# A two-layer transformer kernel on one core: its first stage with token blocks loaded first, square roots on ScalarE, and the last turn's routing in two halves

**Profile.** How to read it: one execution, slowest core, us unless ns; L and a number is a source line. 1 busy time by engine, 2 the same in 40 slices (tenths; PEclk the granted TensorE clock), 3 DMA queues, 4 the chain that set the end, 5 groups by cost and what they waited for, 6 DMA issues and landing times.

```text
span 503.4 us, 9510 instructions
## 1 busy us (share of the span) xinstructions
PE 410.2 (81%) x2592; PEld 335.0 (67%) x2592; DVE 365.2 (73%) x1481; ACT 333.4 (66%) x620; POOL 333.3 (66%) x266
## 2 busy tenths in 40 slices
PE   3868898735999954977868889999999999999876
PEld 2656777514998844876646667767677677777665
DVE  4648695511243323888699999999999999999991
ACT  2441424123343513666468999999999999999995
POOL 6315777770555550000049999999999999999995
PEclk9997898776999995577689999999999999999999
DMA  7983220211576616000000000000000000000000
GB/s 218 346 226 119 66 64 23 86 37 49 161 216 192 189 42 167 1 12 1 1 12 10 22 11 15 16 21 21 21 10 21 10 21 21 21 16 16 10 12 23
DMA packets 46515, 32.02 MB, mean 64 GB/s; under 512 B 4155, under 2 KB 42651, under 8 KB 46491
## 3 DMA queue, kind: packets, MB, share of 16 engines
q1 hardware_dynamic: 42635, 25.01, 17.5%
q0 software_dynamic: 2624, 6.43, 3.5%
q10 hardware_dynamic: 1232, 0.31, 0.3%
HBM read 19.02 MB, written 10.62 MB: 59 GB/s over the span
## 4 chain that ended last, share of the span: by engine, by line
POOL 33%; PE 16%; issue 12%; DVE 9%; ACT 6%; DMA 2%; POOLq 1%; ACTq 0%; DVEq 0%; SPq 0%
POOL arena_sb L489 19%; POOL arena_sb L481 11%; PE banks L945 6%; PE banks L955 5%; DVE picked_sb L1477 5%; ACT sc_sb L660 2%; ACT arena_sb L730 1%; DVE xh_sb L1402 1%; POOL slot_rows L441 1%; PE banks L1000 1%; PE banks L1009 1%; PE banks L938 1%; PE banks L990 1%; DVE cmax_sb L1374 1%; DVE sc_sb L1372 1%
## 5 line engine op out<-in xcount | busy, mean ns | idle before, releaser
L489 POOL TENSOR_TENSOR arena_sb<-arena_sb,picked_sb 128x1096 f32<-128x1096 f32 (+1 forms) x46 | 151.9, 3333 | 10.1 <-DVE picked_sb L1477 10.1
L481 POOL TENSOR_TENSOR arena_sb<-near_sb,sim_y_sb 128x1024 f32<-128x1024 f32 (+1 forms) x32 | 74.2, 2343 | 69.0 <-DVE near_sb L1442 69.0
L1477 DVE SCALAR_TENSOR_TENSOR picked_sb<-arena_sb,best_sb,banks 128x548 f32<-128x548 f32 x128 | 90.3, 777 | 0.2 <-POOL arena_sb L481 0.2
L730 ACT ACTIVATE arena_sb<-arena_sb,bsum_sb 128x548 f32<-128x548 f32 x124 | 83.0, 742 | 8.4 <-DVE bsum_sb L1485 7.5
L1089 PEld LDWEIGHTS banks<-ident_sb,arena_sb 128*128 128x128 f32 x496 | 56.3, 150 | 24.8 <-issue 16.2
L722 ACT ACTIVATE arena_sb<-arena_sb 128x2192 f32<-128x2192 f32 x32 | 65.5, 2048 | 0.2
L1089 PE MATMUL banks<-ident_sb,arena_sb 128*128 128x128 f32 x496 | 60.3, 275 | 5.0 <-DVE arena_sb L1490 5.0
L475 POOL DMA_INDIRECT token_rows<-arena_sb,token_of_sb x32 | 30.8, 962 | 36.3 <-DVE arena_sb L1329 27.9
L1054 PEld LDWEIGHTS banks<-xt_sb,w_up_t_sb 128*128 128x128 f32 x256 | 32.8, 200 | 19.5 <-ACT w_t_sb L519 17.6
L1320 DVE TENSOR_SCALAR arena_sb<-banks 128x512 f32<-128x512 f32 x16 | 11.1, 691 | 45.3 <-PE banks L945 45.3
L1079 PE MATMUL banks<-w_down_t_sb,h_sb 128*128 128x128 f32 x256 | 35.7, 285 | 8.9 <-DVE x_all_sb L1496 8.9
(11 more groups left out here) (177 smaller groups left out, 848.0 us busy)
## 6 DMA issues: line engine op xcount, KB each, us to landing
w_sb<-w SPq DMA_DIRECT2D x32, 256.0 KB, 3.3
slot_rows<-arena_sb POOLq DMA_DIRECT2D x4, 528.0 KB, 8.7
arena_sb<-slot_rows SPq DMA_DIRECT2D x16, 132.0 KB, 2.3
x_all_sb<-x SPq DMA_DIRECT2D x8, 256.0 KB, 3.3
token_rows<-x_all_sb SPq DMA_DIRECT2D x8, 256.0 KB
x_all_sb<-token_rows SPq DMA_DIRECT2D x8, 256.0 KB, 4.9
xt_sb<-x_t_sb SPq DMA_DIRECT2D x32, 64.0 KB, 1.8
out<-x_all_sb SPq DMA_DIRECT2D x32, 64.0 KB, 1.5
```

Source lines behind the costliest of these rows:

```text
L481: pool.tensor_tensor(vv[p][:, 0:n, 0:DENSE].rearrange("p h (i j) -> p h i j", i=XI), near[p][:, 0:n, TOP:2 * TOP].unsqueeze(3).broadcast_t ...
L489: pool.tensor_tensor(pp[p][:, heads, :], pp[p][:, heads, :], picked[p][:, heads, :], ALU.mult).then_inc(weighed, 1)
L730: ins = act.activation(pp[p][:, h, :], pp[p][:, h, :], ACT.Silu, scale=bsum[p][:, h:h + 1])
L1477: ins = dve.scalar_tensor_tensor(out=picked[p][:, h, :], in0=vv[p][:, h, 0:WIDE], scalar=best[p][:, h, TOP - 1:TOP], in1=scores_of(p), op0 ...
```

**Starting point.**

| what | us |
|---|---|
| median of 3 runs | 508.42 |
| the 3 runs | 508.42, 506.26, 510.72 |
| the profiled execution: its time | 505.18 |
| the profiled execution: its span in the trace | 503.4 |
| mean granted clock of TensorE in it | 0.908 of full speed |
| first stage, until PE begins on the experts' slots | 118.67 |
| busy in the span: PE, DVE, ACT, POOL | 410.2, 365.2, 333.4, 333.3 |

**Computes.**

```python
x = x + _L0_xattn_ref(_layernorm(x), ctx_1024, Wq, bq, Wk, bk, Wv, bv, Wo, bo, 16)  # 16 heads, 4 keys each
x = x + _L0_ffn_ref(_layernorm(x), Wg, w1, w2)                                      # 16 experts, one for each token
x = x + _L1_xattn_ref(_layernorm(x), ctx_1024, ctx_1024)                            # causal
x = x + _L1_ffn_ref(_layernorm(x), W_up, W_down, W_q, keys, down_embed, up_embed)   # dense + product keys
```

```python
gate = softmax(xr @ Wg); idx = argmax(gate); gates_s = gate[idx]
onehot = one_hot(idx, E)
loc = sum((cumsum(onehot, axis=0) - 1) * onehot, axis=1)   # how many earlier tokens chose this expert
valid = loc < C                                            # C = 256 rows for each expert
dispatched = zeros((E, C + 1, d)).at[idx, min(loc, C)].set(xr)
```

**Patch.** Three things are changed, all in the first stage.

1. SP's queue: the blocks of all four turns stand at its head, ahead of all weights. The rule that a block waits for the one of the turn before in its half stays.
2. Both roots are made on ScalarE as exp(-0.5 ln(v + eps)), two activations each, with the table set that holds both loaded once at the start (the load that stood ahead of the second attention is dropped). POOL keeps only the two operations of the shift (`shifts1`, `shifts2`). DVE's `choice_shift` of a turn moves behind the next turn's first `shift` and waits for the root alone.
3. The last turn's routing is decided in two halves of 4 tiles. Half 0 uses PSUM bank 7 and is decided as soon as its own logits are there; half 1 uses bank 0. The row numbers of both halves are made by DVE in four operations (`rows` on DVE), and POOL scatters half 0 and then half 1. The running count of turn 3 is no longer made.

The core of the diff:

```diff
             def load_blocks(i):
                 for p in two:
-                    sp.wait_ge(x_in[p], 16 + 32 * i)
-                    sp.dma_start(x_all[:, bass.ds(i * TT + p * BT, BT), 0:D],
-                                 x_rows[:, bass.ds(i * TT + p * BT, BT), :]).then_inc(x_in[p], 16)
-                    sp.dma_start(ctx_t[:, bass.ds(i * TT + p * BT, BT), :],
-                                 a["ctx_t"][:, bass.ds(i * TT + p * BT, BT), :]).then_inc(x_in[p], 16)
-
-            load_blocks(0)
-            load_blocks(1)
+                    blk = slice(i * TT + p * BT, i * TT + p * BT + BT)
+                    if i:
+                        sp.wait_ge(x_in[p], 16 + 32 * i)
+                    sp.dma_start(x_all[:, blk, 0:D], x_rows[:, blk, :]).then_inc(x_in[p], 16)
+                    sp.dma_start(ctx_t[:, blk, :], a["ctx_t"][:, blk, :]).then_inc(x_in[p], 16)
+
+            for i in range(NI):
+                load_blocks(i)
 
...
-            def roots1(i):
-                pool.wait_ge(stat1_ready, 2 * i + 2)
+            def shifts1(i):
+                pool.wait_ge(root1_ready, i + 1)
                 if i:
                     pool.wait_ge(xn_ready, 2 * i)
-                step(pool.tensor_scalar(ve[:, :], mv[:, :, 1], EPS, None, ALU.add))
-                step(pool.tensor_tensor(rstd[:, :], ve[:, :], minus_half[:, :], ALU.pow))
                 step(pool.tensor_tensor(nb[:, :], mv[:, :, 0], rstd[:, :], ALU.mult))
                 pool.tensor_scalar(nb[:, :], nb[:, :], -1.0, None, ALU.mult).then_inc(rstd1_ready, 1)
 
-            def roots2(i):
-                tiles = slice(i * TT, i * TT + TT)
-                pool.wait_ge(stat2_ready, 2 * i + 2)
-                step(pool.tensor_scalar(ve2[:, :], mv2[:, :, 1], EPS, None, ALU.add))
-                step(pool.tensor_tensor(x_all[:, tiles, AT_RSTD], ve2[:, :], minus_half[:, :], ALU.pow))
-                step(pool.tensor_tensor(ve2[:, :], mv2[:, :, 0], x_all[:, tiles, AT_RSTD], ALU.mult))
-                pool.tensor_scalar(x_all[:, tiles, AT_SHIFT], ve2[:, :], -1.0, None, ALU.mult).then_inc(rstd2_ready, 1)
+            def shifts2(i, half):
+                of = half or slice(0, TT)
+                tiles = slice(i * TT + of.start, i * TT + of.stop)
+                pool.wait_ge(root2_ready, part(i, half))
+                step(pool.tensor_tensor(ve2[:, of], mv2[:, of, 0], x_all[:, tiles, AT_RSTD], ALU.mult))
+                pool.tensor_scalar(x_all[:, tiles, AT_SHIFT], ve2[:, of], -1.0, None, ALU.mult).then_inc(rstd2_ready, 1)
 
...
-            def scatters(i, p):
-                pool.wait_ge(gate_ready, i + 1)
-                hold(pool, rows_ready, i + 1)
+            def scatters(i, p, half=None):
+                pool.wait_ge(gate_ready, part(i, half))
+                pool.wait_ge(rstd2_ready, part(i, half))
+                hold(pool, rows_ready, part(i, half))
                 for t in range(p * BT, p * BT + BT):
...
-            roots1(1)
-            for i in range(NI):
-                roots2(i)
+            shifts1(1)
+            for i in range(NI - 1):
                 counts(i)
+                shifts2(i, None)
                 rows(i)
                 if i == 0:
                     pool.wait_ge(zeroed, 64)
                 scatters(i, 0)
                 if i + 2 < NI:
-                    roots1(i + 2)
+                    shifts1(i + 2)
                 scatters(i, 1)
+            for p in two:
+                shifts2(NI - 1, TT_HALVES[p])
+                scatters(NI - 1, p, TT_HALVES[p])
...
+            step = Steps(act, act_steps)
+
+            def roots1(i):
+                act.wait_ge(stat1_ready, 2 * i + 2)
+                step(act.activation(ve[:, :], mv[:, :, 1], ACT.Ln, bias=eps1[:, 0:1]))
+                if i:
+                    act.wait_ge(rstd1_ready, i)
+                act.activation(rstd[:, :], ve[:, :], ACT.Exp, scale=-0.5).then_inc(root1_ready, 1)
+
+            def roots2(i, half=None):
+                of = half or slice(0, TT)
+                act.wait_ge(stat2_ready, 2 * i + of.stop // BT)
+                step(act.activation(ve3[:, of], mv2[:, of, 1], ACT.Ln, bias=eps1[:, 0:1]))
+                act.activation(x_all[:, i * TT + of.start:i * TT + of.stop, AT_RSTD], ve3[:, of], ACT.Exp, scale=-0.5
+                               ).then_inc(root2_ready, 1)
...
+                if more:
+                    roots1(i + 1)
                 probabilities_out(i, 1)
...
+                else:
+                    roots2(i, TT_HALVES[0])
                 attended_out(i, 1)
...
-
+                    roots2(i)
+
+            act.wait_ge(consts, 1)
+            roots1(0)
             normalised(0, 0)
...
-            choice_exps(NI - 1)
+            choice_exps(NI - 1, TT_HALVES[0])
+            roots2(NI - 1, TT_HALVES[1])
+            choice_exps(NI - 1, TT_HALVES[1])
             for n, (lo, hi) in enumerate(pieces):
...
+                half = TT_HALVES[p] if i == NI - 1 else None
+                if half:
+                    pe.wait_ge(u_ready, NB)
+                for t in range(BT):
+                    ins = pe.matmul(routing(half)[:, (p * BT + t) * NE:(p * BT + t + 1) * NE], xh_t[p][:, t, :], wg_c[:, :],
                                     start=True, stop=True)
...
+            def places(i, half=None):
+                of = half or slice(0, TT)
+                o = routing(half)[:, 256:256 + of.stop * NE]
+                pe.wait_ge(oh_ready, part(i, half))
+                pe.matmul(o[:, of.start * NE:], before[:, :], onehot[:, of, :], start=True, stop=False)
+                for t in range(of.stop - 1):
+                    after = max(t + 1, of.start)
+                    left = of.stop - after
+                    pe.matmul(o[:, after * NE:].rearrange("p (b e) -> p b e", b=left), ones_bf[:, :],
                               onehot[:, t:t + 1, :].broadcast_to([P, left, NE]), start=False, stop=False)
                 if i:
                     pe.wait_ge(carry_ready, i)
-                pe.matmul(o.rearrange("p (b e) -> p b e", b=TT), ones_bf[:, :],
-                          carry[:, :].unsqueeze(1).broadcast_to([P, TT, NE]), start=False, stop=True).then_inc(loc_mm, 1)
+                left = of.stop - of.start
+                pe.matmul(o[:, of.start * NE:].rearrange("p (b e) -> p b e", b=left), ones_bf[:, :],
+                          carry[:, :].unsqueeze(1).broadcast_to([P, left, NE]), start=False, stop=True).then_inc(loc_mm, 1)
...
+                else:
+                    places(i, TT_HALVES[0])
                 logits(i, 1)
...
+            places(NI - 1, TT_HALVES[1])
             for n, (lo, hi) in enumerate(pieces):
...
+            def choices(i, half=None):
+                of = half or slice(0, TT)
+                n = of.stop - of.start
+                lg = routing(half)[:, of.start * NE:of.stop * NE].rearrange("p (b e) -> p b e", b=n)
+                numbers = expert_less[:, :].unsqueeze(1).broadcast_to([P, n, NE])
+                dve.wait_ge(lg_mm, 2 * i + of.stop // BT)
                 if i:
...
+                    dve.wait_ge(lshift_ready, i)
+                step(dve.tensor_reduce(lmax[:, of], lg, AXX, ALU.max))
+                step(dve.tensor_tensor(logit[:, of, :], lg, lmax[:, of].unsqueeze(2).broadcast_to([P, n, NE]), ALU.subtract))
...
+            def choice_shift(i, half=None):
+                of = half or slice(0, TT)
+                n = of.stop - of.start
+                dve.wait_ge(root2_ready, part(i, half))
+                if i:
+                    dve.wait_ge(gate_ready, i)
+                dve.tensor_tensor(lexp[:, of, :], logit[:, of, :],
+                                  x_all[:, i * TT + of.start:i * TT + of.stop, AT_RSTD].unsqueeze(2).broadcast_to([P, n, NE]),
                                   ALU.mult).then_inc(lshift_ready, 1)
...
+            def rows(i, of):
+                tiles = slice(i * TT + of.start, i * TT + of.stop)
+                step(dve.scalar_tensor_tensor(out=row_f[:, of], in0=e_less[:, of], scalar=float(CAP), in1=token_number[:, tiles],
+                                              op0=ALU.mult, op1=ALU.subtract))
+                dve.wait_ge(loc_ready, part(i, of))
+                step(dve.tensor_tensor(row_f[:, of], row_f[:, of], loc[:, of], ALU.add))
+                step(dve.scalar_tensor_tensor(out=row_f[:, of], in0=loc[:, of], scalar=float(CAP), in1=row_f[:, of],
+                                              op0=ALU.is_lt, op1=ALU.mult))
+                for p in two:
+                    dve.wait_ge(scattered[i % 2][p], 16 * BT * (i // 2))
+                dve.tensor_tensor(scatter_row[i % 2][:, of], row_f[:, of], dump_row[:, tiles], ALU.add).then_inc(rows_ready, 1)
+
...
                 shift(i, 0)
                 if j is not None:
+                    choice_shift(j)
                     locations(j)
...
                     keys_values(i + 1, 1)
+                if not more:
```

(16 more changed lines are left out.)

85 lines of the change are left out of this document (36 added, 49 removed).

**Forecast.** The prediction took the bound to be POOL's last scatter ahead of the experts, delayed by four stalls; 1.5 + 7.0 + 0.4 + 5.0 + 4.0 = 17.9 us off the median 508.42 gave 490.5 us, range 487 to 497.

**After the run.** Change in run time: -3.8%.

| | median, us | runs from to | profiled execution | its span | granted clock |
|---|---|---|---|---|---|
| before | 508.56 (4 runs) | 506.26 to 510.72 | 505.18 | 503.4 | 0.908 |
| changed | 488.19 (4 runs) | 486.89 to 488.90 | 488.88 | 487.1 | 0.905 |

The ratio is 0.9616, with a 95% interval of 0.9585 to 0.9647. Forecast were 490.5 us and a range of 487 to 497.

A forecast was written before the change was run, and what follows sets the result against it.

The forecast's parts named there:

- The blocks at the head: End of turn 0: DVE's 6.96 us wait for turn 2's blocks goes, 7.0 us, plus 0.4 from turn 1's faster clock.
- Turns 1 and 2: ACT normalises sooner without POOL's root, `choice_shift` leaves the way of `shift`, scores may run faster: 5.0 us, 4.1 to 5.8.
- 0.8 us each more: Scores in turns 1 and 2 may run at turn 0's speed, 0.8 us gained each; the clock may miss once.
- The start: First root and shift ahead of ACT's first normalisation take 1.2 us instead of 2.74: 1.5 us earlier, 1.2 to 1.6.
- The last turn: Deciding in halves issues the last scatter 22.5 us behind `shift` instead of 26.5: 4.0 us, 1.9 to 4.4.
- the 6.5 us for half 0's logits: In the last turn half 0's logits are there 6.5 us behind `shift`, its row numbers at 11.5.
- The sum: All terms of the first stage together: 17.9 us gained, from 12.7 to 19.7.
- From the slots to the end: From PE's start on the slots to the kernel's end: 384.7 us, as before.
- The signs: Trace marks expected: last scatter near 95, slots near 101, `shift`s some 18 us apart; wrong if POOL idles or the rest lengthens.
- The head of the queue doesn't do it: Rival, 5%: blocks still land late, at 36 us, DVE waits again; 10.5 us gained, 497.9 us.
- Slower: Rival, 2%: POOL's descriptors take longer beside a denser DVE; at 0.95 us more each, 513 us.
- The low end: Rival, 17%: clock stays low in the turns, last decisions late, some load wait left; 12.7 us gained, 495.7 us.

The follow-up runs named there:

- loads_only: The kernel before with only the token blocks of all turns moved to the head of SP's load queue; 501.87 us, ratio 0.9872; run again, 502.71 us.
- part B: The part of the change that makes both roots on ACT and puts `choice_shift` behind the next turn's `shift`; built alone it measured 500.44 us, ratio 0.9847.
- filler: The changed kernel plus four matmuls without use in PE's idle time ahead of the last turn's transposes; 486.25 us, ratio 0.9579.
- roots_only: The changed kernel with the loads of turns 2 and 3 back behind the weights and the last turn's routing in one piece; 500.44 us, ratio 0.9847.
- loads_last: The changed kernel with only the loads of turns 2 and 3 back behind the weights; 500.96 us, ratio 0.9865.
- zero_late: As loads_last, but POOL fills the zero tile and issues the four zeroing DMAs behind the shifts of turn 1; 497.08 us, ratio 0.9776.
- after: The changed kernel itself, all three parts together, against the kernel before; 488.19 us, ratio 0.9616; run again unchanged, 486.82 us.
- early: The changed kernel with POOL's shift for the next turn's block put behind two scatters instead of four; 485.75 us, ratio 0.9560.
- best: As early, with the last turn's shift column made by DVE in one 128x4 operation per half instead of by POOL; 483.61 us, ratio 0.9522.
- no_halves: The changed kernel with the last turn's routing in one piece and its row numbers made by POOL; 490.31 us, ratio 0.9638.
- rows_pool: The changed kernel with the row numbers of both halves made by POOL's seven operations instead of DVE's four; 490.56 us, ratio 0.9651.

**Why the prediction was right.**

**The blocks at the head, 7.0 + 0.4: measured 7.96.** Until `shift` of block 0 the gain was 7.08 us, and between the two `shift`s 0.88, at the upper bound of 0.9, with TensorE at 1.00 throughout. Against the second trace of the kernel before the two would be 8.24 and 1.33, for its blocks came 0.9 us later and its clock stayed low for longer; so the agreement within 0.6 us is in part luck of the trace. But the term had a condition which I hadn't named: it holds only with the roots on ACT. Without them 3.6 of its 7.75 us are lost again at half clock and in waits for POOL, in the pieces to turns 0, 2 and 3 (loads_only, twice).

**Turns 1 and 2, 5.0 with bounds of 4.1 to 5.8: measured 6.89, outside the bounds.** ACT's head start was as forecast (1.15 and 2.26 for 1.2 and 2.05). The stretch from there to `shift` of block 0 fell from 8.60 to 6.59 and from 8.60 to 6.58 us. Of this 1.00 and 0.39 us are `choice_shift` and POOL's root gone from ahead of `shift`, as forecast (1.04 and 0.4). The step that failed is "0.8 us each more" with "may miss once", of which I took 0.9 us in all: it priced the clock by the scores alone. The way from the normalisation to the end of the scores fell from 7.56 to 6.55 and from 8.17 to 6.54 us, 2.64 in all, since the clock stayed at 1.00 in both turns and every matmul on this way had its share. (Two times 0.8 on 4.1 is also 5.7, not 5.8.) `choice_shift` behind `shift` gave back 0.40 and 0.15, not 0.3 each.

**The start, 1.5: measured 1.09 at the first normalisation and 0.85 at `shift`.** Root and shift took the 1.2 us forecast (9.04 to 10.24), but the statistics ahead of them ended 0.45 later than before. The second traces have 11.08 and 10.63, which gives 0.45 only. Over the kernels with part B the piece up to `shift` went from 19.10 to 19.70, and it was 20.40 and 20.15 in the two traces of before, so the term is worth 0.5 to 1.3.

**The last turn, 4.0 with bounds of 1.9 to 4.4: measured 3.20.** The narrow operations took 0.22 us (64 wide) and 0.16 (4 wide), less than the 0.27 taken. The step that failed is the 6.5 us for half 0's logits: at half clock they ended at 8.31, the row numbers were there at 12.31 and not at 11.5, and POOL waited 1.80 us for them. Where the clock held (filler), the logits ended at 6.46 and the last scatter came at 22.37, and I had put it at 22.5. In its attribution the step was off: the kernel without halves has already 2.2 of these 3.2 us (24.38 against 26.54), since the second root, 2.1 us of POOL's time, stood in front of the last rows too.

**The sum.** 18.95 for 17.9 at the slots: two terms too small by 0.56 and 1.89, two too large by 0.65 and 0.80. That they cancel down to 1.05 us is luck: the clock alone made one term too small, where it held, and another too large, where it fell.

**From the slots to the end "384.7 us as before": 387.4.** No edit touches this stage, and over all 14 traces it took 384.7 to 387.9, with 384.7 and 385.9 for the same kernel before. The trace that I forecast from had the lowest value of all. That was known in part: its 505.18 stood 3.2 us under the median, and taking the gain off the median kept this from entering the time: 508.56 - 18.95 = 489.6, against 488.19 and 486.82 in its two sets of runs.

**The signs.** The last scatter was issued at 94.00 for "near 95", PE was on the slots at 99.72 for "near 101", and the `shift`s of block 1 stood 16.6 to 17.5 us apart for "some 18". Both signs that I had named for being wrong appeared as well, POOL idle ahead of the last scatters (1.80 us) and a longer rest of the kernel (387.4 us). That the time still lies in the range, 2.3 us under the forecast, rests on the luck told above and not on every step.

**The rivals.** "The head of the queue doesn't do it" needed blocks that land at 36 us: they did in roots_only, loads_last and zero_late at 38 to 41, where their loads stood behind the weights, and in no kernel where they stood at the head. "Slower", by descriptors that take longer beside a denser DVE, fell: all scatters of after by their tile, as in the earlier trace rows, read

```profile
L446 POOL DMA_INDIRECT slot_rows<-x_all_sb,scatter_row_sb x32: 954/964/1149, 37.2 to 94.0; - x32
```

with a median of 964 ns where it was 962. The Trainium skill, SBUF — State Buffer, "Who interferes with whom", warned of a DVE instruction with two SBUF inputs beside a GpSimd one that reads SBUF. What the two traces show is that the rule's place isn't here, since these 32 instructions kept their length in both. The Trainium skill, ScalarE: Activation LUTs, "Table sets: the hidden batching unit", has the logarithm and the exponential in one set; the trace agrees, for the roots on ACT brought no table load into the turns, and after the one at 5.90 us the next comes at 236.31.

"The low end", with the clock low in the turns, came true in the last turn only.

**What to carry to other kernels.**

Two stalls on one path hide each other: the early loads alone gave 4 us, the roots alone 6, both 18, so price a change's parts together, and ask of each part alone which wait takes the place of the one removed. An idle TensorE can be paid twice, for the idle time and then for matmuls at half speed: in the kernel before half speed made the way from the normalisation to the end of the scores 1.0 and 1.6 us longer, and loads_only lost 2.45 us in turn 0. But it is paid only where TensorE's work ends last: POOL's root hid it in the kernel before, where the stretch took 8.60 us at either clock, and in early's tail it cost nothing. So look first for what the next engine really waits for. Bulk writes with no due time (here 2.1 MB of zeros) belong behind the loads that somebody waits for; that is shown with the blocks behind the weights, and wasn't tried with them at the head.

**What the runs showed of the hardware.**

A GpSimd indirect DMA starts 0.55 to 0.98 us behind the end of arithmetic on GpSimd (before at 74.35, after at 43.69; 0.83 in after's last turn, at 90.12) and 0.93 behind row numbers that VectorE makes, against 0.30 between two of them. Two operations of 0.2 us in the row of scatters cost 1.17 us where best took them out between the halves. The four zeroing DMAs from GpSimd's queue, moved from 11.80 to 24.00 us, shortened SyncE's hold in the issue of one 256 KB load from 13.16 to 7.97 us. And TensorE's clock fell or held in the last turn of kernels whose idle stretches read alike (2.79 us busy of 4 from 72 to 76 in no_halves and rows_pool, where it held until 79, 2.84 and 2.78 in the two traces of after, where it fell at 74.6 and 75.2); what decides it isn't shown.
